# One fused attention and feed-forward block: its operations assigned to the engines and ordered anew

## The chip, the core and the metric

One core of one Trainium2 chip runs one program. Its five engines work through five queues of instructions of their own: TensorE (PE) multiplies, VectorE (DVE), ScalarE (ACT) and GpSimd (POOL) work element by element, and SyncE (SP) starts transfers. An instruction waits at the head of its queue until the semaphores that it names have been raised; what stands behind it waits with it. The metric is the time of one execution in microseconds (us).

## The reference, cut to what matters

x is 4 x 256 rows of 256, ctx 4 x 256 x 256; the three weights are 1024 x 256, 1024 x 256 and 256 x 1024.

```python
x = x + tanh(g_xattn[0]) * xattn(layernorm(x), ctx)
x = x + tanh(g_ffn[0]) * ffn(layernorm(x), w_gate, w_up, w_down, ln_weight)

def xattn(x, ctx):    # both rounded to fp8: x by row and 128 columns, ctx by 128 x 128 block
    return einsum('emk,enk->emn', quant_fp8_rows(x), quant_fp8_blocks(ctx))

def ffn(x, ...):      # weights rounded to -1, 0, 1 by their mean; rows rounded to 8 bits by their maximum
    h = silu(bit_linear(x, w_gate)) * bit_linear(x, w_up)
    h = ln_weight * h * rsqrt(mean(h * h) + eps)
    return bit_linear(h, w_down)
```

## The kernel before, in words

The 1024 rows of x are eight tiles t of 128 rows, two to a batch b; tiles 0 to 3 are the first half (i = 0) and 4 to 7 the second. Everything is in SBUF at once. The code is one block of small functions for each engine, and below them a list of calls. The order of these lists is the order of the queues, written out by hand; nothing else sets it. Many operations have a function of the same name on several engines, and only the list says which is used.

For each half, the mean and variance of every tile are taken (`x_stats`, `x_aggr`, VectorE), the tile is centred to `xc` (`centre_x`), the largest values of its rows (`x_amaxes`, `x_max`) and the roots (`root_1`, GpSimd) give a scale and its inverse (`x_invert`, tile x_inv), and `scale_x` multiplies (x_v). Three casts to fp8, `halve_x`, `small_x` and `low_x`, hold the value in parts, which TensorE adds up as it transposes them (`turn_x`); `move_x` takes the sum out of PSUM. ctx goes the same way (`ctx_amax`, `ctx_column_max`, `ctx_diagonal`, `ctx_clip`, `ctx_invert`, `scale_ctx`, `halve_ctx`, `small_ctx`, `low_ctx`, `turn_ctx`, `move_ctx`). `attn(t)` multiplies the two; `add_attn(t)` scales the products and adds x, which is x1.

The weights: `abs_sum` (ScalarE) and `weight_sum` (TensorE) give the mean, `round_weights` rounds to int16, `ternary` clips to -1, 0, 1, `turn_weights` transposes and `move_weights` takes the result out.

Then x1 is treated by batch as x was: `x1_stats`, `x1_aggr`, `centre_x1`, `row_amax2`, `row_max2`, `root_2`, `row_invert2`, `quant_2`, `turn_q2`, `move_q2`. For each tile follow the products `gate(t)` and `up(t)` on TensorE, silu on ScalarE (also called `gate`), their product h on VectorE (`gated`), the sum of squares (`square_sum`, ScalarE), the weighting of h by ln_weight (`weigh_h`, tile hw), the largest value of a row (`h_amax`), the scale (`root_3` on GpSimd, `row_max3`, `row_invert3`), the rounding to 8 bits (`quant_3`), the transpose (`turn_q3`, `move_q3`), the product with the down weights (`down`) and the sum with x1 (`residual`), which is stored.

h has three buffers, hw four, silu, q2 and q3 two each. The gate and up products have one PSUM buffer each: gate(t + 1) waits for silu(t), and up(t + 1) for h(t). In the kernel before GpSimd centres tiles 1, 6 and 7 of x and 2, 3, 4 and 6 of x1, weighs all eight h, rounds the down weights and quantises batch 3 of x1 and tile 3 of h.

Of the kernel before, what the change touches and what calls it, by code (L numbers as in the profile page):

```python
# [39 lines left out]
def flamingo_gated_block(  # L40
# [29 lines left out]
    with ExitStack() as stack:  # L70
# [76 lines left out]
        amax3 = sb("amax3", [P, T])  # L147
        m3 = sb("m3", [P, T, 2])
# [73 lines left out]
        s_wtern = sem("weight_ternary")  # L222
# [6 lines left out]
        s_pa = sem("attn_first_scaled")  # L229
# [25 lines left out]
        s_q3 = [sem(f"h_quantised{t}") for t in range(T)]  # L255
        s_q3p = sem("h_transposed")
        s_q3T = [sem(f"h_transposed_on_chip{t}") for t in range(T)]
        s_dmm = sem("down_products")
        s_y = sem("y_done")
# [6 lines left out]
        MIX = ()  # L266

# [6 lines left out]
        def wait_all(eng, sems, items):  # L274
            for n in items:
                eng.wait_ge(sems[n], 1)

        @block.sync
        def _(sp):
# [31 lines left out]
            for b in range(B - 1):  # L311
                sp.wait_ge(s_y, J * (b + 1))
                sp.dma_start(out_v[:, b], y[:, J * b:J * (b + 1), :]).then_inc(s_out, 16)
            for j in range(J):
                sp.wait_ge(s_y, T - J + j + 1)
                sp.dma_start(out_v[:, B - 1, j], y[:, T - J + j, :]).then_inc(s_out, 16)
# [3 lines left out]
        def _(pool):  # L320
# [118 lines left out]
            def add_x(t):  # L439
# [945 lines left out]
```

## Time and profile before

| | |
|---|---|
| median of 3 runs | 79.77 us (79.75 to 79.91) |
| the profiled execution | 79.86 us |
| its span, first to last instruction | 78.0 us |
| busy: PE, DVE, ACT, POOL | 48.7, 64.4, 55.2, 60.7 us |
| instructions of PE, DVE, ACT, POOL | 400, 160, 76, 88 |

A busy time is the sum over the span. A row of a timeline gives the start, the length, the engine, the line of the program, the operation, the tile written and the tiles read, the shapes and, in brackets, how long the engine had stood idle and which instruction ended that.

### The profile page before, as it was taken

How to read it: one execution, taken by the hardware profiler on the slowest of the kernel's cores; microseconds unless marked ns; L12 is line 12 of the kernel's file. 1: busy time of each engine (PE TensorE's matmuls, PEld its weight loads, DVE VectorE, ACT ScalarE, POOL GpSimd, SP SyncE). 2: the span in 40 equal slices, each digit the busy share in tenths (PEclk: the TensorE clock that was granted, in tenths of full speed). 3: DMA queues.
4: the chain of work that ended last, by engine and by line, in shares of the span. 5: the costliest groups of instructions: out<-in, count | busy, mean ns of one | idle time of the engine just before them, and what ended most of it. 6: DMA issues, size and time to landing. Idle time of an engine off the chain costs nothing.

```text
span 78.0 us, 1372 instructions
## 1 busy us (share of the span) xinstructions
PE 48.7 (62%) x400; PEld 33.3 (43%) x400; DVE 64.4 (82%) x160; ACT 55.2 (71%) x76; POOL 60.7 (78%) x88
## 2 busy tenths in 40 slices
PE   0000336596586388784199779578599887869660
PEld 0000023596475086540054336136185465757640
DVE  0288978959999998992999999988993999789940
ACT  6050286999999599740589899999869999892200
POOL 6857499499999238749579999999999999997300
PEclk9999999999999975899957999999999999999999
DMA  1899999995000000000000000000000003003042
GB/s 28 273 276 331 301 380 351 368 416 233 0 0 0 4 8 4 0 0 0 0 0 0 0 0 4 0 0 8 0 0 0 0 22 117 0 19 124 0 182 87
DMA packets 4859, 6.90 MB, mean 88 GB/s; under 512 B 244, under 2 KB 3572, under 8 KB 4852
## 3 DMA queue, kind: packets, MB, share of 16 engines
q1 hardware_dynamic: 4852, 6.82, 25.4%
q8 instruction: 3, 0.05, 0.3%
q14 instruction: 4, 0.03, 0.1%
HBM read 5.77 MB, written 1.05 MB: 87 GB/s over the span
## 4 chain that ended last, share of the span: by engine, by line
POOL 37%; DVE 27%; issue 21%; PE 5%; ACT 4%; DMA 3%; DVEq 0%; POOLq 0%
POOL hw L480 13%; DVE h L969 5%; POOL x1c L453 4%; POOL m L484 3%; DMA x_sb<-in_x_dram 3%; DVE amax L981 3%; POOL xc L349 3%; POOL m L449 3%; POOL x_v L356 2%; POOL c_v L365 2%; ACT wuT L614 2%; DVE x L905 2%; DVE x L911 2%; DVE w_int L864 2%; DVE xqT L869 1%
## 5 line engine op out<-in xcount | busy, mean ns | idle before, releaser
L480 POOL TENSOR_TENSOR hw<-h,lnw 128x1024 f32<-128x1024 f32 x8 | 18.1, 2274 | 0.0
L654 ACT ACTIVATE silu<-ps_g,row_scale 128x1024 f32<-128x1024 f32 x8 | 8.9, 1113 | 4.0 <-POOL row_scale L472 3.4
L981 DVE TENSOR_REDUCE amax<-hw 128x1 f32<-128x1024 f32 x8 | 9.6, 1214 | 1.9 <-POOL hw L480 1.9
L1255 PE MATMUL ps_g<-wgT,q2T 128*128 128x512 f16 x32 | 9.1, 410 | 3.1 <-ACT silu L654 2.7
L969 DVE SCALAR_TENSOR_TENSOR h<-ps_u,row_scale,silu 128x1024 f32<-128x1024 f32 x8 | 10.2, 1279 | 0.0
L1255 PE MATMUL ps_u<-wuT,q2T 128*128 128x512 f16 x32 | 8.7, 395 | 2.2 <-DVE h L969 2.2
L662 ACT ACTIVATE h_sq<-h 128x1025 f16<-128x1025 f32 x8 | 8.5, 1057 | 0.0
L670 ACT ACTIVATE q<-hw,inv 128x1024 f32<-128x1024 f32 x6 | 6.9, 1154 | 0.5 <-DVE inv L992 0.4
L1298 PE MATMUL ps_d<-wdT,q3T 128*128 128x256 f16 x48 | 6.2, 272 | 1.6 <-DVE y L1012 1.0
L1162 PE MATMUL ps_x<-ident_f,c_pmax 128*32 128x128 f32 x4 | 1.2, 414 | 9.3 <-DVE c_pmax L833 9.3
L570 ACT ACTIVATE xc<-x_sb,mv 128x256 f32<-128x256 f32 x4 | 2.0, 509 | 6.3 <-DVE mv L752 6.3
L349 POOL TENSOR_SCALAR xc<-x_sb,mv 128x256 f32<-128x256 f32 x3 | 4.1, 1371 | 2.4 <-DVE mv L752 2.3
L748 DVE BATCH_NORM_STATS2 bn<-x_sb 128x6 f32<-128x256 f32 x8 | 3.1, 401 | 3.4 <-DMA x_sb<-in_x_dram 3.4
L453 POOL TENSOR_SCALAR x1c<-x,mv 128x256 f32<-128x256 f32 x4 | 4.6, 1150 | 1.8 <-DVE mv L921 1.6
L1255 PEld LDWEIGHTS ps_g<-wgT,q2T 128*128 128x128 f16 x32 | 3.0, 101 | 6.8 <-issue 3.7
L1284 PE MATMUL ps_spare<-ident,q 128*128 128x128 f16 x64 | 4.9, 219 | 1.4 <-DVE q L999 0.8
L1298 PEld LDWEIGHTS ps_d<-wdT,q3T 128*128 128x128 f16 x48 | 4.4, 97 | 2.7 <-issue 1.3
L1255 PEld LDWEIGHTS ps_u<-wuT,q2T 128*128 128x128 f16 x32 | 3.0, 103 | 5.8 <-issue 3.7
L356 POOL TENSOR_TENSOR x_v<-xc,x_inv 128x1024 f32<-128x1024 f32 x2 | 4.2, 2121 | 1.5 <-DVE x_inv L776 1.5
L1284 PEld LDWEIGHTS ps_spare<-ident,q 128*128 128x128 f16 x64 | 4.1, 98 | 2.6 <-ACT q L670 1.1
L1229 PE MATMUL ps_spare<-ident,w_tern 128*128 128x128 f16 x48 | 3.5, 219 | 1.6 <-DVE w_tern L888 1.4
L484 POOL TENSOR_TENSOR m<-sumsq,half 128x1 f32<-128x1 f32 x8 | 4.5, 556 | 0.0
(121 smaller groups left out, 151.9 us busy)
## 6 DMA issues: line engine op xcount, KB each, us to landing
x_sb<-in_x_dram SPq DMA_DIRECT2D x4, 256.0 KB, 3.7
ctx_sb<-in_ctx_dram SPq DMA_DIRECT2D x2, 512.0 KB, 5.4
wg_sb<-in_L_ffn_w_gate_dram SPq DMA_DIRECT2D x1, 1024.0 KB, 8.6
wu_sb<-in_L_ffn_w_up_dram SPq DMA_DIRECT2D x1, 1024.0 KB, 11.0
wd_sb<-in_L_ffn_w_down_dram SPq DMA_DIRECT2D x1, 1024.0 KB, 12.1
out_dram<-y SPq DMA_DIRECT2D x3, 256.0 KB, 2.0
lnw<-in_L_ffn_ln_weight_dram SPq DMA_DIRECT2D x1, 512.0 KB, 9.9
out_dram<-y SPq DMA_DIRECT2D x2, 128.0 KB, 1.7
```

Of the source, the lines that this page charges most:

```text
L349: pool.tensor_scalar(xc[:, t, :], x_sb[:, t, :], mv[:, t, 0:1], -1.0, ALU.subtract, ALU.mult).then_inc(s_xc[t], 1)
L453: pool.tensor_scalar(x1c[:, t, :], x1[:, t, :], mv2[:, t, 0:1], -1.0, ALU.subtract, ALU.mult).then_inc(s_x1c[t], 1)
L480: pool.tensor_tensor(hw[:, t % HW_BUFS, :], h[:, t % 3, 0:F], lnw[:, :], ALU.mult).then_inc(s_hw[t], 1)
L484: pool.tensor_tensor(m3[:, t, 1:2], sumsq[:, t:t + 1], half[:, t:t + 1], ALU.pow).then_inc(s_rms, 1)
L654: act.activation(silu[:, t % 2, :], ps_g[:, :], ACT.Silu, scale=row_scale[:, t, GATE:GATE + 1]).then_inc(s_silu, 1)
L662: act.activation(h_sq[:, :], h[:, t % 3, :], ACT.Square, scale=Q_UNIT * F**-0.5, accum_out=sumsq[:, t:t + 1]).then_inc(s_sumsq, 1)
L670: act.activation(q3[:, t % 2, :], hw[:, t % HW_BUFS, :], ACT.Copy, scale=inv3[:, t, 0:1], bias=MAGIC).then_inc(s_q3[t], 1)
L969: dve.scalar_tensor_tensor(h[:, t % 3, 0:F], ps_u[:, :], row_scale[:, t, UP:UP + 1], silu[:, t % 2, :], ALU.mult, ALU.mult).then_inc(s_h, 1)
L981: dve.tensor_reduce(amax3[:, t:t + 1], hw[:, t % HW_BUFS, :], AX.X, ALU.max, apply_absolute_value=True).then_inc(s_amax3, 1)
L1255: last = pe.matmul(ps[:, c * BANK:(c + 1) * BANK], q2T[:, (t // J) % 2, t % J, k, :], wT[:, k, c * BANK:(c + 1) * BANK], start=(k == 0), s ...
L1284: last = pe.transpose(ps_q3T[t % 2][:, c * P:(c + 1) * P], low_half(q3[:, t % 2, c * P:(c + 1) * P]), ident[:, :])
L1298: pe.matmul(ps_down[t], q3T[:, t % 2, c, :], wdT[:, c, :], start=(c == 0), stop=False)
```

## The change

The operations are the same but for where and when they run. Functions that are no longer called are taken out, and each weight has its own semaphore for its clipped form, so that the three may come in any order. A few helpers for splitting a tile and for sharing the last sum are added with empty lists (`Y_SHARED`, `SPLIT`), so they do nothing here.

What goes elsewhere: the centring of x (1, 6 and 7 from GpSimd to ScalarE), the centring of x1 (1 from ScalarE to VectorE, 2, 3, 4 and 6 from GpSimd to ScalarE), `halve_ctx(0)` (ScalarE to VectorE), `ctx_diagonal(1)` and `move_x(0)` (VectorE to ScalarE), the rounding of the weights (gate from ScalarE to VectorE, up from VectorE to GpSimd, down from GpSimd to ScalarE), `quant_2` of batches 0 and 1 (ScalarE to GpSimd), `weigh_h(4)` (GpSimd to VectorE), `quant_3` of tiles 0 and 2 (ScalarE to GpSimd) and 3 (GpSimd to ScalarE), and `move_q3` of 2 and 7 (VectorE to ScalarE).

```diff
-        s_wtern = sem("weight_ternary")
+        s_wtern = [sem("gate_ternary"), sem("up_ternary"), sem("down_ternary")]
...
             x_amaxes(0)
-            ctx_amax(0)
             x_max(0)
             x_invert(0)
+            ctx_amax(0)
...
             h_amax(3)
-            gated(5)
-            row_max3(2)
+            weigh_h(4)
+            row_max3(3)
             residual(0)
```

The order of VectorE near the start, before: xc is the centred x, x_amax its largest values, c_pmax those of ctx, x_m and x_inv the scale of x and its inverse.

```order
L756 TENSOR_SCALAR xc<-x_sb,mv 128x256
L762 TENSOR_REDUCE x_amax<-xc 128x8
L833 TENSOR_REDUCE c_pmax<-ctx_sb 128x8
L769 SCALAR_TENSOR_TENSOR x_m<-x_amax,x_m 128x4x2
L776 RECIPROCAL x_inv<-x_m 128x12
```

The same place of VectorE's queue now:

```order
L718 TENSOR_SCALAR xc<-x_sb,mv 128x256
L724 TENSOR_REDUCE x_amax<-xc 128x8
L731 SCALAR_TENSOR_TENSOR x_m<-x_amax,x_m 128x4x2
L738 RECIPROCAL x_inv<-x_m 128x12
L772 TENSOR_REDUCE c_pmax<-ctx_sb 128x8
```

The reduction of ctx has moved behind the inverse of x.

ScalarE from the sum of the gate weights (w_junk<-wg_sb) to the transposed gate weights (wgT), before; xqT and cqT are the transposed x and ctx, w_int the rounded weights.

```order
L595 ACTIVATE w_junk,w_abs<-wg_sb 128x2048
L588 ACTIVATE c_parts<-c_v 128x1024
L595 ACTIVATE w_junk,w_abs<-wu_sb 128x2048
L602 ACTIVATE w_int<-wg_sb,w_inv 128x2048
L595 ACTIVATE w_junk,w_abs<-wd_sb 128x2048
L610 ACTIVATE cqT<-ps_u 128x1024
L614 ACTIVATE wgT<-ps_spare 128x1024 x2
```

The same stretch of ScalarE's queue now:

```order
L559 ACTIVATE w_junk,w_abs<-wg_sb 128x2048
L534 ACTIVATE xc<-x_sb,mv 128x256
L559 ACTIVATE w_junk,w_abs<-wu_sb 128x2048
L540 ACTIVATE c_diag<-ident_f,c_cmax 32x8
L570 ACTIVATE xqT<-ps_g 128x1024
L574 ACTIVATE cqT<-ps_u 128x1024
L559 ACTIVATE w_junk,w_abs<-wd_sb 128x2048
L546 ACTIVATE x_parts<-x_v 128x1024
L578 ACTIVATE wgT<-ps_spare 128x1024 x2
```

The halving of ctx and the rounding of the gate weights have left; a centring, the second diagonal and the move of x have come, and the move of ctx stands ahead of the sum of the down weights.

GpSimd in the last stage, from the weighting of tile 3 on, before: hw is the weighted h, q the rounded x1 or h, m the roots.

```order
L480 TENSOR_TENSOR hw<-h,lnw 128x1024
L489 TENSOR_SCALAR down_gain<-m,inv,w_unit 128x1
L463 TENSOR_SCALAR q<-x1c,inv 128x256 x2
L484 TENSOR_TENSOR m<-sumsq,half 128x1
L489 TENSOR_SCALAR down_gain<-m,inv,w_unit 128x1
L469 TENSOR_TENSOR x_unit<-m,inv 128x2
L472 TENSOR_TENSOR row_scale<-x_unit,w_unit 128x4
L480 TENSOR_TENSOR hw<-h,lnw 128x1024 x2
L484 TENSOR_TENSOR m<-sumsq,half 128x1
L497 TENSOR_SCALAR q<-hw,inv 128x1024
```

The same stretch of GpSimd's queue now:

```order
L449 TENSOR_TENSOR hw<-h,lnw 128x1024
L453 TENSOR_TENSOR m3<-sumsq,half 128x1
L432 TENSOR_SCALAR q2<-x1c,inv2 128x256 x2
L438 TENSOR_TENSOR x1_unit<-m2,inv2 128x2
L441 TENSOR_TENSOR row_scale<-x1_unit,w_unit 128x4
L458 TENSOR_SCALAR down_gain<-m3,inv3,w_unit 128x1
L466 TENSOR_SCALAR q3<-hw,inv3 128x1024
L449 TENSOR_TENSOR hw<-h,lnw 128x1024
L453 TENSOR_TENSOR m3<-sumsq,half 128x1
```

Where two weightings followed each other (tiles 4 and 5) one is left (tile 5), and a quantising of h (tile 2) stands ahead of it.

## Rows read from the trace of the kernel before

**Rows 1.** The page: busy time of each engine; the chain's shares.

```profile
PE 48.7 (62%) x400; PEld 33.3 (43%) x400; DVE 64.4 (82%) x160; ACT 55.2 (71%) x76; POOL 60.7 (78%) x88
POOL 37%; DVE 27%; issue 21%; PE 5%; ACT 4%; DMA 3%; DVEq 0%; POOLq 0%
```

**Rows 2.** The timeline of VectorE from 36 us: instructions that waited for GpSimd.

```profile
36.57 0.69 DVE L931 TENSOR_REDUCE amax<-x1c 128x2 f32<-128x512 f32 x1 [1.41 <-POOL x1c L453]
...
51.40 0.69 DVE L931 TENSOR_REDUCE amax<-x1c 128x2 f32<-128x512 f32 x1 [0.27 <-POOL x1c L453]
...
53.00 0.33 DVE L938 TENSOR_SCALAR m<-amax,m 128x1 f32<-128x1 f32 x2 [0.32 <-POOL m L449]
...
60.29 1.22 DVE L981 TENSOR_REDUCE amax<-hw 128x1 f32<-128x1024 f32 x1 [1.28 <-POOL hw L480]
...
67.35 1.22 DVE L981 TENSOR_REDUCE amax<-hw 128x1 f32<-128x1024 f32 x1 [0.40 <-POOL hw L480]
...
70.19 1.22 DVE L981 TENSOR_REDUCE amax<-hw 128x1 f32<-128x1024 f32 x1 [0.24 <-POOL hw L480]
```

**Rows 3.** The timeline of VectorE to 19 us.

```profile
6.07 1.22 DVE L762 TENSOR_REDUCE x_amax<-xc 128x8 f32<-128x1024 f32 x1 [0.37 <-POOL xc L349]
7.21 1.21 DVE L833 TENSOR_REDUCE c_pmax<-ctx_sb 128x8 f32<-128x1024 f32 x1
...
8.53 0.23 DVE L776 RECIPROCAL x_inv<-x_m 128x12 f32<-128x12 f32 x1
...
17.11 1.22 DVE L762 TENSOR_REDUCE x_amax<-xc 128x8 f32<-128x1024 f32 x1 [0.78 <-POOL xc L349]
18.25 0.68 DVE L826 TENSOR_SCALAR c_parts<-c_parts 128x1024 fp8e4<-128x1024 fp8e4 x1
```

**Rows 4.** The timeline of GpSimd: tile 6, a scaling of each half, the first weighting.

```profile
11.09 1.48 POOL L349 TENSOR_SCALAR xc<-x_sb,mv 128x256 f32<-128x256 f32 x1
12.55 1.89 POOL L365 TENSOR_TENSOR c_v<-ctx_sb,c_inv 128x1024 f32<-128x1024 f32 x1
...
23.56 2.34 POOL L356 TENSOR_TENSOR x_v<-xc,x_inv 128x1024 f32<-128x1024 f32 x1
...
42.01 2.35 POOL L480 TENSOR_TENSOR hw<-h,lnw 128x1024 f32<-128x1024 f32 x1
```

**Rows 5.** The timeline of ScalarE to 22 us.

```profile
4.30 1.04 ACT L570 ACTIVATE xc<-x_sb,mv 128x256 f32<-128x256 f32 x2 [2.30 <-DVE mv L752]
...
15.71 1.91 ACT L595 ACTIVATE w_junk<-wu_sb 128x2048 f16<-128x2048 f32 x1
...
21.41 1.00 ACT L610 ACTIVATE cqT<-ps_u 128x1024 f16<-128x1024 f32 x1
```

**Rows 6.** The load of the up weights: its issue (timeline of SyncE), its landing (page).

```profile
4.70 1.40 SPq L291 DMA_DIRECT2D wu_sb<-in_L_ffn_w_up_dram  x1
...
wu_sb<-in_L_ffn_w_up_dram SPq DMA_DIRECT2D x1, 1024.0 KB, 11.0
```

**Rows 7.** The timeline of VectorE: the first attention sum, the first h.

```profile
24.06 0.60 DVE L905 SCALAR_TENSOR_TENSOR x<-ps_u,gain,x_sb 128x128 f32<-128x128 f32 x2
...
39.61 1.28 DVE L969 SCALAR_TENSOR_TENSOR h<-ps_u,row_scale,silu 128x1024 f32<-128x1024 f32 x1
```

**Rows 8.** Groups by line and shape: busy us, mean ns | idle before.

```profile
L480 POOL TENSOR_TENSOR hw<-h,lnw 128x1024 f32<-128x1024 f32 x8 | 18.1, 2274 | 0.0
...
L1006 DVE COPY q3T<-ps_spare 128x512 f32<-128x512 f32 x3 | 2.0, 680 | 0.0
...
L999 DVE TENSOR_SCALAR q<-hw,inv 128x1024 f32<-128x1024 f32 x1 | 0.8, 754 | 0.0
```

**Rows 9.** TensorE: two of its timeline's gate products; the page's granted clock, forty slices.

```profile
33.99 1.04 PE L1255 MATMUL ps_g<-wgT,q2T 128*128 128x512 f16 x4
...
38.62 1.86 PE L1255 MATMUL ps_g<-wgT,q2T 128*128 128x512 f16 x4 [2.73 <-ACT silu L654]
...
PEclk9999999999999975899957999999999999999999
```

More of the change, by code:

```diff
@@ L255, in flamingo_gated_block @@
         s_q3 = [sem(f"h_quantised{t}") for t in range(T)]
+        s_q3Th = [sem(f"h_transposed_half_on_chip{c}") for c in range(2)]
         s_q3p = sem("h_transposed")
@@ L266, in flamingo_gated_block, with cols_of, scaled3 @@
         MIX = ()
+        Y_SHARED = ()
+        SPLIT = ()
+        def cols_of(c):
+            return slice(c * F // 2, (c + 1) * F // 2)
+        def scaled3(t):
+            return S3 * (t + 1) + (t in SPLIT)
         def fb(buf, r, k):
@@ L276, in wait_all, with wait_y @@
                 eng.wait_ge(sems[n], 1)
+        def wait_y(eng, t):
+            shared = t in Y_SHARED
+            eng.wait_ge(s_yp if shared else s_y, sum((m in Y_SHARED) == shared for m in range(t + 1)))
         @block.sync
@@ L1286, in turn_q3, with down_wait @@
                 last.then_inc(s_q3p, 1)
-            def down(t):
-                pe.wait_ge(s_q3T[t], 1)
+            def down_wait(t):
                 same = [n for n in range(t) if (n in DOWN_X) == (t in DOWN_X)]
-                if same:
-                    pe.wait_ge(s_y, same[-1] + 1)
+                if same and same[-1] in Y_SHARED:
+                    pe.wait_ge(s_ya, Y_SHARED.index(same[-1]) + 1)
+                elif same:
+                    wait_y(pe, same[-1])
                 elif t in DOWN_X:
@@ L1296, in down @@
                     pe.wait_ge(s_dsums, 1)
-                for c in range(FC):
+            def down(t):
+                if t in SPLIT:
+                    pe.wait_ge(s_q3Th[1], 1)
+                else:
+                    pe.wait_ge(s_q3T[t], 1)
+                    down_wait(t)
+                for c in range(FC // 2 if t in SPLIT else 0, FC):
                     pe.matmul(ps_down[t], q3T[:, t % 2, c, :], wdT[:, c, :], start=(c == 0), stop=False)
@@ L1331, in _ @@
             attn(7)
+            turn_q2(2)
             up(2)
             gate(3)
-            turn_q2(2)
             turn_weights(4)
+            turn_weights(5)
             up(3)
-            turn_weights(5)
             gate(4)
+            sum_down()
             up(4)
+            turn_q3(0)
             gate(5)
-            turn_q3(0)
-            sum_down()
             up(5)
+            down(0)
             turn_q2(3)
-            down(0)
             turn_q3(1)
             gate(6)
+            turn_q3(2)
             up(6)
+            gate(7)
             down(1)
-            gate(7)
-            turn_q3(2)
             up(7)
```

352 lines of the change are left out of this document (132 added, 220 removed).

## The prediction, made before the changed kernel was run

> **What bounds the kernel now.** I read the page's shares first, then VectorE's timeline with its idle times, then the start and the middle of GpSimd's and ScalarE's timelines, and last the slices of TensorE's clock. The shares [rows 1] show three engines nearly even, VectorE ahead (64.4 us, 82%), then GpSimd (60.7) and ScalarE (55.2). The chain that ended last belongs 37% to GpSimd and 27% to VectorE: the two hand the path to each other. VectorE's timeline says how. It is busy whenever it can be, and most of its pauses of any size end with a GpSimd instruction: 1.41 us for a centring of x1, then 0.27, 0.32, 1.28, 0.40 and 0.24, four of these six for a GpSimd product or root of the last stage and two for a centring [rows 2]. Near the start it is the same: both amax reductions of x wait for a centring on GpSimd, 0.37 and 0.78 us [rows 3]. So the question for the change is how far it takes GpSimd's work out of VectorE's way, and whether VectorE, ScalarE or TensorE then finds another thing to wait for. All my sums follow VectorE: I give how much sooner ("lead") each of five of its instructions starts. Starts of the changed kernel are estimates, made by adding the durations of this trace in the new order of each queue, with the next instruction of VectorE starting some 0.09 us before the end of the one ahead, as 7.21 against 6.07 + 1.22 shows [rows 3].
>
> **Step 1, the start: lead 1.3 us at x_inv(0).** Before, x_amax(0) starts at 6.07, when GpSimd's centring is done. Now ScalarE centres tiles 0, 1, 2 in a row from 4.30; a pair takes 1.04 [rows 5], so the third ends near 5.72 and x_amax(0) starts at 5.8. The ctx reduction of 1.21 us that stood between it and the inverse [rows 3] is moved behind the inverse. x_inv(0) then starts at 7.23 instead of 8.53: 0.28 of it from the centring, about 1.0 from the reorder. The moved reduction delays the ctx scales by nothing: they start their reduction at 7.4 in place of 7.21, but what used to stand behind them is further up.
>
> **Step 2, the ctx parts: lead 3.6 us at low_ctx(0).** Before, GpSimd centres tile 6 (1.48 us) between its two scalings, so c_v starts at 12.55 [rows 4]; low_ctx(0) is queued on VectorE behind x_amax(1), which waits for tile 7's centring, and starts at 18.25 [rows 3]. Now both centrings go to ScalarE, whose long sums of weights begin at the same time as before since they wait for loads, and c_v starts when c_inv is there, near 11.15. Halves, small and low parts follow each other on VectorE from 13.35: two instructions of 0.68 [rows 3], next one at 14.6. Two queues are passed: ScalarE loses a halving and takes three more centrings, of 0.52 each [rows 5].
>
> **Step 3, the first attention sum: lead 3.75 us at add_attn(0).** Here ScalarE ends the wait. The sum of the up weights cannot start before their load lands: issued at 4.70, landing 11.0 later [rows 6], so 15.7, where it also starts now (15.71, 1.91 long [rows 5]). Behind it stand, in the new order, the ctx diagonal (0.3), the move of x and the move of ctx (1.00 each, less the overlap [rows 5]), then two small products (0.4): 15.7 + 1.9 + 0.3 + 0.9 + 1.0 + 0.5 = 20.3. Before, add_attn(0) started at 24.06 [rows 7]. VectorE rounds and clips the gate weights in this time and is done near 19.2, so it idles 1.1 us, a wait that was not there. The rounding of the up weights on GpSimd (as long as the rounding it gives up) lies beside that and lands before its clip is due at 22.9.
>
> **Step 4, to the first h: the lead falls to 3.2 us at h(0).** Before, 39.61 - 24.06 = 15.55 us lie between add_attn(0) and h(0) [rows 7], 1.6 of them waits (1.41 in [rows 2] and a small one), so 13.95 is work. Moved into this stretch are two instructions as long as a c_parts of 0.68 [rows 3] (the clip of the up weights, a part of ctx) and two shorter ones (a centring of x1, an inverse): about +1.55. New waits: attn(4) comes late by 0.3, since ScalarE moves x and ctx of the second half just ahead of it, and attn(5) by 0.3, since it is now queued behind gate(0). 13.95 + 1.55 + 0.6 = 16.1, so h(0) starts at 20.3 + 16.1 = 36.4. GpSimd's four centrings of x1 are gone; three go to ScalarE and one to VectorE, and GpSimd's two quantisings of x1 fit where it waited.
>
> **Step 5, the eight tiles: lead 5.2 us at the last amax of h.** Before, from 39.61 to 70.19 [rows 2, 7]. Five waits of that stretch, 0.27 + 0.32 + 1.28 + 0.40 + 0.24 = 2.5, are for GpSimd. VectorE gains the weighting of tile 4 and loses the move of q3(2), a copy of 0.68 [rows 8], net 0.59 by issue. The trace has no such product of two SBUF tensors on VectorE; it lies between the quantising of the same size, 0.75 [rows 8], and the h product, 1.28 [rows 7]; I take 1.2, nearer to the latter, because a reduction of one element at a time also takes 1.22 [rows 2]. Net +0.6. Lead 3.2 + 2.5 - 0.6 = 5.1 to 5.2, if GpSimd is no longer waited for. Its own sum says that it just is not: before, it runs from the first weighting at 42.0 [rows 4] to the end of the last, for which VectorE starts at 70.19 [rows 2], with no idle time ahead of any weighting (the 0.0 in [rows 8]): 28.1 us. It loses one weighting, 2.27 on average [rows 8], and has two quantisings of h there in place of one and a centring, which is about even: 25.8. Its first weighting can start when h(0) is done, 36.4 + 1.28 = 37.7, so that ends at 63.5, and VectorE wants the last one at 70.19 - 5.2 = 65.0: 1.5 us to spare.
>
> **The tail** is equal: the last move of q3 goes to ScalarE, with about 0.6 us for 0.68, beside a TensorE that is busy with down(6).
>
> **The sum.** Profiled execution: 79.86 us, with a span of 78.0; the median is 79.77, 0.09 less. 79.86 - 5.2 = 74.7, span 72.8. By ends: small parts of 0.1 us that add up against me in step 4 and 5 (0.7), and a step 4 without its two new waits together with a cheaper product (0.6 + 0.5), give 73.5 to 75.4 for this case alone.
>
> **A rule against it.** GpSimd's x_v takes 2.34 us at 23.56, while VectorE runs a cast of ctx parts up to the start of add_attn(0) at 24.06 [rows 4, 7], where c_v, of the same form, takes 1.89 [rows 4]: GpSimd loses 0.45 there. The Trainium skill, GPSIMD Engine Reference, "Key points", says that GpSimd shares its SBUF interfaces with VectorE and contends with VectorE instructions in a two-port mode or with two SBUF inputs. By that rule the new product of tile 4 would hold GpSimd's work beside it; the trace agrees for the first kind and has no row of the second. The sum by rows is 74.7, with the rule's full 1.2 us as well, since that is less than GpSimd's 1.5.
>
> **Rivals.**
> (a) *TensorE at half clock when the first gate products run.* Four products take 1.04 at 33.99 and 1.86 at 38.62, after 2.7 us of waiting for silu, where the granted clock is five tenths in the slice from 39.0 (the 21st), the lower of the two levels (1.2 and 2.4 GHz) [rows 9]. In the new order TensorE has pauses of over a microsecond behind the weight and ctx transposes, and attn(5), for which VectorE waits, stands behind gate(0). Price 0.8, twice if up(0) is hit as well while VectorE waits: 75.5 to 76.3. For: the row; against: the first of the two, at full clock, also behind transposes and a pause or two.
> (b) *GpSimd stays the bound of the tiles.* If the seven weightings go at the slow end (2.37, +0.7 in all), the contended product costs its 1.2 and GpSimd pauses 0.8 for h or for an inverse, it ends 2.7 later, 1.2 more than it has to spare: 75.9. For: the chain of before; against: 2.27 is already an average under such contention.
> (c) *Slower than before: TensorE becomes the bound at half clock in the tiles.* gate, up and down of one tile are three sets of the same number of columns; at half clock each costs 0.82 more [rows 9], 2.5 per tile. The lead of 5.2 is gone at 2.1 tiles; with three tiles 74.7 + 7.5 = 82.2 less what VectorE's waits hide, say 80.5 to 82. For: TensorE waits more often when VectorE is always late; against: before, the clock is nine tenths or more in every slice from the 23rd on (42.9 us) [rows 9], and now the same work falls into less time.
>
> **How the numbers follow.** This forecast 0.62; (a) 0.18; (b) 0.14; (c) 0.06, of which 0.02 near the break-even point. So 74.7; from 73.5 to 76.8 holds the first case, (a) and (b) but for their outer ends, over 0.8. A measurement of this kernel tells about 0.2% from no change: faster 0.94, within 0.2% 0.02, slower 0.04.
>
> **What would show it.** Right: x_inv(0) near 7.2, low_ctx(0) near 14.6, add_attn(0) near 20.3 with a VectorE pause of about 1 us for TensorE (behind ScalarE's moves), h(0) near 36.4, the last amax near 65.0; VectorE busy close to 90% of a span near 72.8, GpSimd under 55 us. Wrong: VectorE pausing for a GpSimd weighting over 1 us in the tiles (b), a granted clock near half between 32 and 37 us (a), or waits for products in the tiles (c). A c_v later than 12, or the weight sum later than 15.7, would undo steps 2 and 3.

## The result and the profile after

The changed kernel takes 75.37 us (median; 74.85 to 75.44) against 79.83 before; the ratio of the means is 0.9427, 95% interval 0.9384 to 0.9471. Forecast were 74.7 us and a range of 73.5 to 76.8. The profiled execution took 75.38 us, span 73.6. All starts below are from profiled executions; a difference of times under 0.3 us is within the interval of the changed kernel, so the smaller verdicts rest on rows.

The page of the changed kernel, busy time and chain, as in [rows 1], and the load of the up weights, as in [rows 6]:

```profile
PE 48.7 (66%) x400; PEld 33.4 (45%) x400; DVE 63.3 (86%) x159; ACT 55.7 (76%) x80; POOL 54.8 (74%) x85
DVE 30%; PE 18%; DMA 15%; issue 15%; POOL 8%; ACT 6%; SPq 5%; DVEq 0%; POOLq 0%; ACTq 0%
...
wu_sb<-in_L_ffn_w_up_dram SPq DMA_DIRECT2D x1, 1024.0 KB, 11.1
```

GpSimd had 37% of the chain before and has 8% now. In its place stand TensorE and a load: the chain now starts with the load of the up weights, whose sum on ScalarE holds back the first attention sum.

The timeline of VectorE, in the order of [rows 3], [rows 7] and [rows 2] (start us, us, engine, line, operation, in brackets the idle time ahead and what ended it):

```profile
5.76 1.22 DVE L724 TENSOR_REDUCE x_amax<-xc 128x8 f32<-128x1024 f32 x1 [0.23 <-ACT xc L534]
...
7.30 0.23 DVE L738 RECIPROCAL x_inv<-x_m 128x12 f32<-128x12 f32 x1
...
14.69 0.68 DVE L765 TENSOR_SCALAR c_parts<-c_parts 128x1024 fp8e4<-128x1024 fp8e4 x1
...
20.36 0.61 DVE L830 SCALAR_TENSOR_TENSOR x<-ps_u,gain,x_sb 128x128 f32<-128x128 f32 x2 [1.09 <-PE ps_u L1120]
...
25.05 0.96 DVE L754 TENSOR_SCALAR x_parts<-x_parts 128x1024 fp8e4<-128x1024 fp8e4 x1
...
33.90 0.61 DVE L830 SCALAR_TENSOR_TENSOR x<-ps_spare,gain,x_sb 128x128 f32<-128x128 f32 x2 [0.77 <-PE ps_spare L1120]
...
37.12 1.28 DVE L878 SCALAR_TENSOR_TENSOR h<-ps_u,row_scale,silu 128x1024 f32<-128x1024 f32 x1
...
55.06 1.66 DVE L886 TENSOR_TENSOR hw<-h,lnw 128x1024 f32<-128x1024 f32 x1
56.65 0.20 DVE L896 TENSOR_SCALAR m<-amax,m 128x1 f32<-128x1 f32 x1
...
65.73 1.21 DVE L890 TENSOR_REDUCE amax<-hw 128x1 f32<-128x1024 f32 x1
```

None of the waits of [rows 2] is left. Two waits for TensorE are new, at 20.36 and 33.90; and the product that VectorE took over, at 55.06, takes 1.66 us.

GpSimd's timeline, its scaling of ctx as in [rows 4] and the stretch beside VectorE's product:

```profile
11.23 2.20 POOL L378 TENSOR_TENSOR c_v<-ctx_sb,c_inv 128x1024 f32<-128x1024 f32 x1 [1.48 <-DVE c_inv L790]
...
54.54 1.12 POOL L466 TENSOR_SCALAR q<-hw,inv 128x1024 f32<-128x1024 f32 x1
55.62 2.97 POOL L449 TENSOR_TENSOR hw<-h,lnw 128x1024 f32<-128x1024 f32 x1
...
63.07 2.37 POOL L449 TENSOR_TENSOR hw<-h,lnw 128x1024 f32<-128x1024 f32 x1
```

ScalarE's timeline where [rows 5] stood, with the wait for ctx of the second half:

```profile
15.80 1.91 ACT L559 ACTIVATE w_junk<-wu_sb 128x2048 f16<-128x2048 f32 x1 [0.58 <-DMA wu_sb<-in_L_ffn_w_up_dram]
...
17.90 1.00 ACT L570 ACTIVATE xqT<-ps_g 128x1024 f16<-128x1024 f32 x1
18.80 1.00 ACT L574 ACTIVATE cqT<-ps_u 128x1024 f16<-128x1024 f32 x1
...
32.31 1.02 ACT L574 ACTIVATE cqT<-ps_g 128x1024 f16<-128x1024 f32 x1 [0.68 <-PE ps_g L1084]
```

TensorE's timeline, the transposes of the second half and the first gate products, and the page's granted clock in forty slices, as in [rows 9]:

```profile
26.71 2.72 PE L1084 MATMUL ps_spare<-ident,x_parts 128*128 128x128 f16 x24 [1.52 <-DVE x_parts L749]
29.56 2.72 PE L1084 MATMUL ps_g<-ident,c_parts 128*128 128x128 f16 x24
...
33.88 1.04 PE L1163 MATMUL ps_g<-wgT,q2T 128*128 128x512 f16 x4
...
PEclk9999999999999955569999999999999999999999
```

Each set of 24 transposes takes 2.72 us, at a granted clock of five and six tenths (the lower of the two levels, 1.2 and 2.4 GHz), after TensorE had stood idle for 1.52 us. The first gate products run at 1.04, the higher level.

GpSimd's weightings, the group that answers to [rows 8] (busy us, mean ns, idle before):

```profile
L449 POOL TENSOR_TENSOR hw<-h,lnw 128x1024 f32<-128x1024 f32 x7 | 16.8, 2397 | 0.3 <-DVE h L878 0.3
```

| instruction of VectorE | start before | forecast | start after | lead forecast | lead measured |
|---|---|---|---|---|---|
| x_inv(0) | 8.53 | 7.23 | 7.30 | 1.3 | 1.23 |
| low_ctx(0) | 18.25 | 14.6 | 14.69 | 3.6 | 3.56 |
| add_attn(0) | 24.06 | 20.3 | 20.36 | 3.75 | 3.70 |
| h(0) | 39.61 | 36.4 | 37.12 | 3.2 | 2.49 |
| last amax of h | 70.19 | 65.0 | 65.73 | 5.2 | 4.46 |
| end (time of the execution) | 79.86 | 74.7 | 75.38 | 5.2 | 4.48 |

So in this execution everything that was missed, 0.7 us, was missed between add_attn(0) and h(0). The tiles, the stretch from h(0) to the last amax, shrank from 30.58 to 28.61 us, by 1.97, as forecast (5.2 - 3.2).

### The profile page after: what moved, and what is told of

Same layout as the page of the kernel before. It is cut to its first block, busy times and chain, and to the rows that moved or that the text cites. A ratio compares the mean times of both kernels' runs of the same rounds, so it can differ in the third digit from the quotient of the medians.

```text
span 73.6 us, 1375 instructions
## 1 busy us (share of the span) xinstructions
PE 48.7 (66%) x400; PEld 33.4 (45%) x400; DVE 63.3 (86%) x159; ACT 55.7 (76%) x80; POOL 54.8 (74%) x85
## 4 chain that ended last, share of the span: by engine, by line
DVE 30%; PE 18%; DMA 15%; issue 15%; POOL 8%; ACT 6%; SPq 5%; DVEq 0%; POOLq 0%; ACTq 0%
DMA wu_sb<-in_L_ffn_w_up_dram 15%; DVE amax L890 6%; DVE x L830 5%; DVE x L836 4%; PE ps_g L1084 4%; PE ps_spare L1084 4%; POOL hw L449 3%; DVE h L878 3%; ACT cqT L574 3%; PE ps_u L1163 3%; SPq L298 2%; DVE bn L842 2%; POOL q L466 2%; PE ps_spare L1192 1%; PE ps_g L1163 1%
## 5 line engine op out<-in xcount | busy, mean ns | idle before, releaser
L449 POOL TENSOR_TENSOR hw<-h,lnw 128x1024 f32<-128x1024 f32 x7 | 16.8, 2397 | 0.3 <-DVE h L878 0.3
L1163 PE MATMUL ps_u<-wuT,q2T 128*128 128x512 f16 x32 | 8.2, 378 | 2.2 <-DVE h L878 2.2
L1163 PE MATMUL ps_g<-wgT,q2T 128*128 128x512 f16 x32 | 8.2, 379 | 0.5 <-ACT silu L610 0.3
L626 ACT ACTIVATE q<-hw,inv 128x1024 f32<-128x1024 f32 x5 | 5.8, 1150 | 0.4 <-DVE inv L901 0.4
L378 POOL TENSOR_TENSOR c_v<-ctx_sb,c_inv 128x1024 f32<-128x1024 f32 x2 | 4.4, 2216 | 1.7 <-DVE c_inv L790 1.7
L634 ACT ACTIVATE q3T<-ps_spare 128x512 f32<-128x512 f32 x7 | 4.1, 592 | 1.7 <-PE ps_spare L1192 1.7
L534 ACT ACTIVATE xc<-x_sb,mv 128x256 f32<-128x256 f32 x7 | 3.3, 499 | 2.1 <-DVE mv L714 2.1
```

The costliest lines, as they stand in the source:

```text
L378: pool.tensor_tensor(c_v8[:, cs, :].rearrange("p r (k d) -> p r k d", k=K), ctx_sb[:, cs, :].rearrange("p r (k d) -> p r k d", k=K), c_inv ...
L449: pool.tensor_tensor(hw[:, t % HW_BUFS, :], h[:, t % 3, 0:F], lnw[:, :], ALU.mult).then_inc(s_hw[t], 1)
L626: act.activation(q3[:, t % 2, :], hw[:, t % HW_BUFS, :], ACT.Copy, scale=inv3[:, t, 0:1], bias=MAGIC).then_inc(s_q3[t], 1)
L1163: last = pe.matmul(ps[:, c * BANK:(c + 1) * BANK], q2T[:, (t // J) % 2, t % J, k, :], wT[:, k, c * BANK:(c + 1) * BANK], start=(k == 0), s ...
```

## The experiments

Each kernel below is the changed one with one edit (e7, e10 and e11 with two or three together), but for e6, which is the kernel before with one edit. Ratios are to the kernel before; "tiles" is the time from h(0) to the last amax in the profiled execution. The last column is the ratio's difference from 0.9427, times 79.86 us. e0 was timed beside e1 to e3; beside the later ones ran only the kernel before, so differences of 0.3 us and less count for little there.

| run | ratio, 95% interval | add_attn(0) | h(0) | tiles | against the changed kernel, us |
|---|---|---|---|---|---|
| changed kernel | 0.9427, 0.9384 to 0.9471 | 20.36 | 37.12 | 28.61 | |
| e0, the same again | 0.9424, 0.9395 to 0.9453 | 20.68 | 36.95 | 28.64 | 0.0 |
| e1, ctx reduction first | 0.9499, 0.9462 to 0.9536 | 20.89 | 37.82 | 28.61 | +0.6 |
| e2, product back on GpSimd | 0.9546, 0.9517 to 0.9575 | 19.68 | 36.66 | 29.69 | +1.0 |
| e3, move of x first | 0.9398, 0.9369 to 0.9427 | 19.68 | 36.99 | 28.62 | -0.2 |
| e4, 52 extra products | 0.9493, 0.9460 to 0.9525 | 20.51 | 36.77 | 28.62 | +0.5 |
| e5, GpSimd waits | 0.9406, 0.9382 to 0.9430 | 20.63 | 36.89 | 28.62 | -0.2 |
| e7, e3 and e4 | 0.9528, 0.9496 to 0.9561 | 20.15 | 36.76 | 28.61 | +0.8 |
| e8, 13 extra products | 0.9403, 0.9374 to 0.9432 | 20.91 | 37.18 | 28.64 | -0.2 |
| e9, product sooner | 0.9392, 0.9370 to 0.9415 | 20.23 | 36.52 | 28.53 | -0.3 |
| e10, e3, e8 and e9 | 0.9392, 0.9348 to 0.9436 | 19.90 | 36.72 | 28.52 | -0.3 |
| e11, e3 and e9 | 0.9368, 0.9342 to 0.9394 | 19.73 | 36.55 | 28.53 | -0.5 |

**e0: the changed kernel again.**

> The changed kernel as it is, timed beside the three below on one chip. Both theories: 75.4 us (74.8 to 75.5 as in its first runs), so that differences of 0.3 us can be told.

It gave 75.36 us, ratio 0.9424. The profiled execution shows what varies by itself. add_attn(0) came 0.32 later: 0.11 of that because the up weights' sum started at 15.91 in place of 15.80, and 0.20 because the first two attention products took 0.58 us in place of 0.38, at a granted clock of 0.50 (the lower level). And turn_ctx(1), the second set of 24 transposes, took 1.50 us in place of 2.72. TensorE's timeline, then VectorE's:

```profile
20.06 0.58 PE L1120 MATMUL ps_u<-cqT,xqT 128*128 128x256 f16 x2 [1.39 <-ACT cqT L574]
...
27.03 2.72 PE L1084 MATMUL ps_spare<-ident,x_parts 128*128 128x128 f16 x24 [1.72 <-DVE x_parts L749]
29.88 1.50 PE L1084 MATMUL ps_g<-ident,c_parts 128*128 128x128 f16 x24
```

```profile
35.22 0.61 DVE L830 SCALAR_TENSOR_TENSOR x<-ps_spare,gain,x_sb 128x128 f32<-128x128 f32 x2
```

With that, add_attn(4) did not wait. add_attn(5), the row at 35.22, did: VectorE was free from 35.09, and attn(5), behind gate(0), ended at 35.18. From add_attn(0) to h(0) passed 16.27 us, not 16.76. So the 0.77 us wait of the first profile belongs to executions in which the lower clock lasts through both sets, and no experiment below is judged by that wait alone.

**e1: the ctx reduction back ahead of the inverse of x.** Step 1 gave the reorder about 1.0 us of lead at x_inv(0).

```diff
             x_amaxes(0)
+            ctx_amax(0)
             x_max(0)
             x_invert(0)
-            ctx_amax(0)
```

> One reorder undone: the reduction of ctx stands ahead of the scale of x again, as before the change. Theory 1 (step 1's lead matters, through GpSimd): x_inv(0) 1.1 us later, x_inv(1) too, GpSimd's scaling and rounding of the up weights end near 23.7 in place of 22.8, and VectorE's clip of the up weights, which starts at 23.04 now, waits until then: 0.7 us later at the end, 76.1 us. Theory 2 (the load of the up weights and ScalarE set add_attn(0), so that the lead of step 1 is spent in VectorE's wait of 1.09 us there): add_attn(0) stays at 20.4 and the time is 75.4, within 0.2.

It costs 0.6 us. VectorE's timeline: the reduction waits for its load, x_inv(0) comes at 8.92 in place of 7.30, low_ctx(0) at 16.04 in place of 14.69.

```profile
7.59 1.22 DVE L772 TENSOR_REDUCE c_pmax<-ctx_sb 128x8 f32<-128x1024 f32 x1 [0.48 <-DMA ctx_sb<-in_ctx_dram]
...
8.92 0.23 DVE L738 RECIPROCAL x_inv<-x_m 128x12 f32<-128x12 f32 x1
...
20.89 0.61 DVE L830 SCALAR_TENSOR_TENSOR x<-ps_u,gain,x_sb 128x128 f32<-128x128 f32 x2 [0.32 <-PE ps_u L1120]
...
24.17 0.69 DVE L813 TENSOR_SCALAR w_tern<-w_int 128x2048 f16<-128x2048 int16 x1 [0.52 <-POOL w_int L415]
```

At add_attn(0) the edit is covered: that wait only shrinks, from 1.09 to 0.32, and the 0.5 us by which add_attn(0) comes later are those by which the up weights' sum began later in this execution (16.33, not 15.80). The cost is the new wait of 0.52 us, with 0.09 of lost overlap 0.61, for GpSimd's rounding of the up weights, which stands behind the late second x_v: from add_attn(0) to h(0) passed 16.93 us, 0.66 more than in e0. (It is 0.17 more than in the first profile, because add_attn(4) waited 0.31 here and 0.77 there.) That is the size of the ratio's 0.6, against 0.7 expected; that the reorder is hidden altogether falls.

**e2: the weighting of tile 4 back on GpSimd.**

```diff
 # GpSimd
             quant_3(2)
+            weigh_h(4)
             weigh_h(5)
 # VectorE
             h_amax(3)
-            weigh_h(4)
             row_max3(3)
```

> One part undone: the weighting of tile 4 goes back to GpSimd, ahead of tile 5's. Theory 1 (GpSimd would bound the tiles with it): GpSimd gets 2.4 us more, less the 0.6 by which tile 5's is stretched now, so its last weighting ends near 67.2 in place of 65.4; VectorE is 1.66 us faster but waits; the last amax starts near 67.2 in place of 65.7: 76.9 us. Theory 2 (GpSimd has room, 1.5 us by the prediction's sum, and VectorE alone is the bound): VectorE loses 1.66 us of work and the time falls to 74.0 or stays.

It costs 1.0 us, in the tiles (29.69 against 28.61). One row of VectorE's timeline shows where:

```profile
57.55 1.22 DVE L891 TENSOR_REDUCE amax<-hw 128x1 f32<-128x1024 f32 x1 [2.08 <-POOL hw L449]
```

The mechanism is the one expected and the size is smaller. VectorE is given back its product, 1.59 us from its start to the next instruction's, and waits 2.08 in its place, with another 0.09 for the start that can no longer lie under the end of the instruction ahead: +0.58. The other 0.5 lies in three rows behind it: row_max3(3) now stands right behind the amax that it reads and starts after its end (53.49 + 1.20, start 54.80: 0.20 later than with the product between), row_max3(4) waits for GpSimd's root, which ends at 59.98 (start 60.02: 0.14), and the last amax waits for GpSimd's last weighting, which ends at 66.32 (start 66.35: 0.13). GpSimd bounds the tiles again.

**e3: ScalarE moves x ahead of the sum of the up weights.** By step 3 the move stood behind that sum and held back add_attn(0).

```diff
             centre_x(7)
+            move_x(0)
             abs_sum(UP)
             ctx_diagonal(1)
-            move_x(0)
             move_ctx(0)
```

> ScalarE moves the first half of x out of PSUM ahead of the sum of the up weights, in the 0.58 us in which it waits for their load. Theory 1 (step 3: ScalarE's queue behind that load ends VectorE's wait): the move of ctx ends 0.5 us sooner, the sum of the up weights 0.4 later, add_attn(0) starts near 19.9 in place of 20.36 and the end comes 0.3 to 0.5 sooner: 75.0. Theory 2 (the 0.5 us is lost again in the wait for attn(4) at 33.9, which low_ctx(1) and the transposes set): under 0.15 at the end. Rival: the later sum of the up weights delays the rounding on GpSimd, 0 to 0.3 slower.

add_attn(0) comes 0.68 sooner, h(0) 0.13 sooner, and the time falls by 0.2 us, which is within the interval. VectorE's timeline names the two waits that took the rest:

```profile
19.68 0.61 DVE L830 SCALAR_TENSOR_TENSOR x<-ps_u,gain,x_sb 128x128 f32<-128x128 f32 x2 [0.40 <-PE ps_u L1120]
22.89 0.69 DVE L813 TENSOR_SCALAR w_tern<-w_int 128x2048 f16<-128x2048 int16 x1 [0.43 <-POOL w_int L415]
33.77 0.61 DVE L830 SCALAR_TENSOR_TENSOR x<-ps_spare,gain,x_sb 128x128 f32<-128x128 f32 x2 [0.77 <-PE ps_spare L1120]
```

The wait at 22.89 is again for GpSimd's rounding of the up weights, the one at 33.77 again for the transposes at the lower clock. e2 shows the same without this edit: there the up weights landed sooner (their sum starts at 14.94), add_attn(0) also came at 19.68, and the clip of the up weights waited 0.60 us for the rounding.

**e4: TensorE kept busy in its pauses.** 52 products of 128 columns, which nothing reads, fill TensorE's pauses between 22 and 29 us.

```diff
             weight_sum(DOWN)
+            keep_busy(16)
             attn(3)
             turn_weights(2)
             turn_weights(3)
+            keep_busy(24)
             turn_x(1)
+            keep_busy(12)
             turn_ctx(1)
```

> 52 products of 128 columns that nobody reads are added to TensorE's queue in its pauses between 22 and 29 us (16 ahead of attn(3), 24 ahead of turn_x(1), 12 ahead of turn_ctx(1)). Theory 1 (the wait of 0.77 us for attn(4) is TensorE at half clock: turn_x(1) and turn_ctx(1) take 2.72 us each there, 1.50 at full clock): both near 1.5, turn_ctx(1) ends near 30.9, ScalarE moves ctx right behind x, add_attn(4) starts as soon as VectorE is free, near 33.0, and the time falls by 0.5 to 0.8: 74.7. Theory 2 (the wait is low_ctx(1), queued late on VectorE, and ScalarE's two moves; the clock hides): the wait stays above 0.5 and the time at 75.4.

The granted clock stays at nine tenths or more in all slices but the last, both sets of transposes take 1.50 us, add_attn(4) does not wait, and h(0) comes at 36.77. Its last instruction on VectorE starts at 70.61, 0.34 sooner than in the changed kernel. Yet it is 0.5 us slower. The page shows what is behind that, at the very end (queue, packets, MB; then the last stores with their median time to landing):

```profile
q8 instruction: 4, 0.07, 0.4%
...
out_dram<-y SPq DMA_DIRECT2D x2, 128.0 KB, 2.5
```

The changed kernel has three transfers of instructions and lands these stores in 1.7 us; here there are four, and the stores take 2.5. The DMA queues from 66 us on show one of the four beside the last stores, where the changed kernel has none:

```profile
q8 instruction: 1, 0.02, 0.4%
```

Neither theory gave a slower kernel. Whether the number of instructions did it, or TensorE's work, this run leaves open; e8 tells the two apart.

**e5: GpSimd's weighting of tile 5 waits for VectorE's of tile 4.** If the two products shut each other out, separating them should shorten VectorE's.

```diff
             quant_3(2)
+            pool.wait_ge(s_hw[4], 1)
             weigh_h(5)
```

> One wait is added: GpSimd starts the weighting of tile 5 only when VectorE has done that of tile 4, so the two no longer run at once. Theory 1 (they slow each other: VectorE's product takes 1.66 us and GpSimd's 2.97 where the others take 2.37): VectorE's takes 1.2 to 1.35, GpSimd's 2.4 and ends at about the same time; the time falls by 0 to 0.4: 75.1. Theory 2 (1.66 us is what this product takes on VectorE): 1.66 stays, GpSimd's ends up to 0.9 later and the time rises by up to 0.5: 75.8.

GpSimd's product falls from 2.97 to 2.00 us, but ends no sooner: at 58.59 as before, in tiles that began 0.23 sooner. VectorE's does not fall (1.67), and the tiles stay at 28.62. GpSimd's timeline says why:

```profile
54.31 1.12 POOL L466 TENSOR_SCALAR q<-hw,inv 128x1024 f32<-128x1024 f32 x1
56.59 2.00 POOL L449 TENSOR_TENSOR hw<-h,lnw 128x1024 f32<-128x1024 f32 x1 [1.16 <-DVE hw L887]
```

VectorE's product runs from 54.84 to 56.51, so quant_3(2) is still beside it until 55.43. From there to its end are 1.08 us: a product that began only when GpSimd was done would look like this. The edit took away the wrong neighbour. The 0.2 us by which the run is faster is not from here, since the tiles are as long as before.

**e6: the kernel before, with only the weighting of tile 4 on VectorE.**

```diff
 # GpSimd
-            weigh_h(4)
             weigh_h(5)
 # VectorE
             row_max3(3)
+            weigh_h(4)
             h_amax(4)
```

> The kernel before with one part of the change alone: the weighting of tile 4 runs on VectorE, ahead of its amax. Theory 1 (before, VectorE waits for GpSimd's weightings at tiles 4, 6 and 7, 1.28 + 0.40 + 0.24 us): VectorE does the product in the wait of 1.28, the two later waits go since GpSimd is 2.3 us sooner, and the time falls by 0.5 to 0.9: 79.1. Theory 2 (only the whole change pays, since the chain changes over to VectorE at once): within 0.2 of 79.8.

A gain of 0.5 us or more, or no change, was expected, and the ratio is 1.0047 (1.0031 to 1.0062): a loss of 0.4 us. VectorE's and then GpSimd's timeline at that place:

```profile
58.92 2.60 DVE L976 TENSOR_TENSOR hw<-h,lnw 128x1024 f32<-128x1024 f32 x1
```

```profile
58.44 2.00 POOL L480 TENSOR_TENSOR hw<-h,lnw 128x1024 f32<-128x1024 f32 x1 [0.51 <-issue]
60.40 1.54 POOL L484 TENSOR_TENSOR m<-sumsq,half 128x1 f32<-128x1 f32 x1
```

Here GpSimd's product comes first and takes its 2.00 us; VectorE's, begun 0.48 later, takes 2.60 and ends 1.08 after GpSimd's product. Then GpSimd's root of a single column, 0.56 before, takes 1.54 and ends 0.42 after VectorE's. In each pair the later one does its work after the earlier one's end. The wait of 1.28 us in [rows 2] is replaced by a product that is itself a wait. The gain of the change in the tiles is therefore not had by this part alone, but in an order in which the two do not meet for long.

**e7: e3 and e4 together.**

> Both at once on the changed kernel: the early move of x (75.16 us alone, against 75.36 beside it) and the extra products on TensorE. Theory 1 (two waits in a row, each of which hides the gain of the other's removal): 74.2 to 74.5, more than the two alone together. Theory 2 (they are independent, or the clock does not matter): 74.5 to 75.2.

Both theories missed: 76.17 us, 1.0 above the upper end of theory 2 and 1.7 above that of theory 1. h(0) comes at 36.76, no sooner than in e4, with add_attn(0) at 20.15 and a 0.23 us wait for GpSimd's rounding; and the end is e4's once more, four instruction transfers and last stores that take 2.9 us.

**e8: the clock held with 13 products in place of 52.** They have 512 columns each and stand at the same three places (4, 6 and 3).

```diff
+                    pe.matmul(ps_g[:, 0:4 * P], ident[:, :], xqT[:, 0:2, :, :].rearrange("p t k m -> p (t k m)"),
+                              start=True, stop=True)
```

> The changed kernel with 13 extra products of 512 columns (nothing reads them) in TensorE's pauses between 21.6 and 29.5 us: 4 ahead of attn(3), 6 ahead of turn_x(1), 3 ahead of turn_ctx(1). The run with 52 extra products of 128 columns held the clock (turn_x(1) and turn_ctx(1) 1.50 us each, add_attn(4) without a wait, h(0) at 36.77) and yet took 75.75 us, with four instruction transfers in place of three and stores that landed in 2.3 to 2.7 us in place of 1.7. Theory 1 (the number of instructions did that, through one more instruction transfer at the end): with 13 in place of 52 there are again three transfers and the stores land in 1.7 us, the clock is held as well, and what the tiles gain at their start reaches the end: 74.8 to 75.1 us against 75.37. Theory 2 (work of TensorE in the pauses costs elsewhere, whatever the number of instructions): stores slow again, 75.5 to 75.9 us. Theory 3 (13 products do not hold the clock): turn_x(1) and turn_ctx(1) keep 2.72 us each and the time is 75.2 to 75.5.

Both sets of transposes take 1.50 us, there are three instruction transfers again, and the stores land in 1.7:

```profile
q8 instruction: 3, 0.05, 0.3%
...
out_dram<-y SPq DMA_DIRECT2D x2, 128.0 KB, 1.7
```

So e4's loss came with the number of instructions; the columns are the same (13 x 512, 52 x 128). The gain is less clear: the ratio of 0.9403 is 0.2 us below the changed kernel's, inside its interval. In this execution the clock fell ahead of the added products, the first of which starts at 23.51: the first attention products took 0.58 us, as in e0, and with the up weights' sum at 16.14 add_attn(0) came at 20.91. From add_attn(0) to h(0) pass 16.27 us, exactly as in e0, which held no clock. In that stretch the clock is worth 0.5 us in an execution where both sets fall to the lower level, and nothing in one where the second does not.

**e9: VectorE's product ahead of the amax of tile 3.** It then meets only GpSimd's short operations.

```diff
             row_invert3(2)
+            weigh_h(4)
             h_amax(3)
-            weigh_h(4)
             row_max3(3)
```

> The changed kernel with one exchange on VectorE: weigh_h(4) ahead of h_amax(3) in place of behind it. It then starts near 53.9 us, beside GpSimd's short operations (53.8 to 54.5, of 2 to 4 elements per partition) and the start of quant_3(2), and no longer beside hw(5). Theory 1 (VectorE's product of two SBUF tiles and GpSimd's long operations shut each other out, which is why it took 1.66 us and hw(5) 2.97): the product takes 1.1 to 1.3 us, hw(5) 2.0 to 2.4 and ends about 0.6 us sooner (58.0), the h_amax that follow come 0.4 sooner, and the time is 74.8 to 75.1 us against 75.37. Theory 2 (the product takes 1.66 us whatever runs beside it, and hw(5) 2.97 because it stands behind quant_3(2)): both durations stay, and the time is 75.3 to 75.5.

The durations are those of mutual exclusion. VectorE's timeline, then GpSimd's:

```profile
53.35 1.20 DVE L886 TENSOR_TENSOR hw<-h,lnw 128x1024 f32<-128x1024 f32 x1
54.47 1.21 DVE L890 TENSOR_REDUCE amax<-hw 128x1 f32<-128x1024 f32 x1
55.79 0.21 DVE L896 TENSOR_SCALAR m<-amax,m 128x1 f32<-128x1 f32 x1
...
56.38 1.20 DVE L890 TENSOR_REDUCE amax<-hw 128x1 f32<-128x1024 f32 x1
57.65 1.28 DVE L878 SCALAR_TENSOR_TENSOR h<-ps_u,row_scale,silu 128x1024 f32<-128x1024 f32 x1
```

```profile
53.46 1.15 POOL L441 TENSOR_TENSOR row_scale<-x_unit,w_unit 128x4 f32<-128x4 f32 x1
...
55.99 2.00 POOL L449 TENSOR_TENSOR hw<-h,lnw 128x1024 f32<-128x1024 f32 x1
```

The product takes 1.20 and hw(5) 2.00 us; and a GpSimd product of four elements per partition, 0.20 elsewhere, takes 1.15, to the end of VectorE's product at 54.55. Theory 2 of this run falls. The time, 75.02, lies where theory 1 put it, but not for its reason: the tiles are only 0.08 us shorter (28.53). Of the 0.46 us that the product gave up, VectorE pauses 0.11 ahead of the 55.79 row and 0.07 ahead of the 57.65 row, and loses 0.09 of overlap at each: 0.36. The rest of the 0.3 us stems from an h(0) at 36.52, ahead of the edit, and is not this edit's.

**e10 and e11: what helped, together.** e11 has the edits of e3 and e9, e10 those of e3, e8 and e9.

> The changed kernel with three edits together: weigh_h(4) ahead of h_amax(3) on VectorE (alone 75.02 us), 13 unread products of 512 columns in TensorE's pauses (alone 75.31), ScalarE's move_x(0) ahead of abs_sum(UP) (alone 75.16, with add_attn(4) then waiting 0.77 us for the transposes at half clock). Theory 1 (what move_x gains at add_attn(0), up to 0.7 us, was lost at add_attn(4) to the clock): with the clock held, h(0) comes 0.4 to 0.6 us sooner than in the changed kernel (36.5 or sooner), and with 0.35 us of the exchange on VectorE in the tiles the time is 74.3 to 74.6. Theory 2 (the 0.43 us wait of the up clip for GpSimd's rounding of the up weights takes it back, whatever the clock): as the exchange alone, 74.9 to 75.1.

> The changed kernel with two edits: weigh_h(4) ahead of h_amax(3) on VectorE, and ScalarE's move_x(0) ahead of abs_sum(UP); no extra products. Theory 1 (the two act in different stages and add): 75.37 less 0.35 less 0.2 us, 74.7 to 74.9. Theory 2 (the gain ahead of the tiles is taken back by the half clock and the rounding of the up weights): 75.0 to 75.1. Beside the kernel with the 13 products it shows what holding the clock is worth.

e10 gave 74.90 us, e11 74.82. In e10 the clock was held in every slice; yet both took 16.82 us from add_attn(0) to h(0), and both waited 0.44 us for GpSimd's rounding of the up weights (e10's row of VectorE):

```profile
23.10 0.69 DVE L813 TENSOR_SCALAR w_tern<-w_int 128x2048 f16<-128x2048 int16 x1 [0.44 <-POOL w_int L415]
```

In e11 the second set of transposes took 1.94 us and add_attn(4) still did not wait. So e10's theory 1 falls: what e3 gains at add_attn(0) is taken back at the up clip, whatever the clock. e11 is the best kernel of this study, at a ratio of 0.9368 (0.9342 to 0.9394) and some 0.5 us faster than the change as it was made; its interval overlaps that of the changed kernel's first runs in the last 0.001 and lies just below e0's. The time is the one of its theory 1, but the rows do not bear that theory out: h(0) at 36.55 is no sooner than in e9 (36.52), which lacks e3's edit, and the tiles are e9's. Of the 0.5 us the rows assign only the 0.08 in the tiles to an edit. The rest lies ahead of h(0), which starts anywhere from 36.52 to 37.12 in the changed kernel, e0, e2, e5 and e9, all the same up to there.

## Why the prediction was right, and where it was not

**What bounds the kernel: right.** The waits of [rows 2] and [rows 3] for GpSimd were the lever. With GpSimd's centrings and one weighting out of VectorE's way the last amax comes 4.46 us sooner. Two parts of that have a price from a run, the reorder 0.6 (e1) and the weighting 1.0 (e2); the moved centrings and roundings were not undone by themselves, so their share is read from the rows and not shown. VectorE is busy 86% of the span, where close to 90% was forecast.

**Steps 1 to 3: right to 0.1 us each in the first profile**, with the new 1.1 us wait at add_attn(0) (1.09) and its cause: the move of ctx ends near 19.8, behind the sum of the up weights that waits for their load. e3 confirms the cause: with the move of x ahead of the sum, the wait falls to 0.40. c_v took 2.20 and not 1.89 [rows 4] without harm. How near it came is in part luck: in e0 the three start at 7.41, 14.81 and 20.68, the last 0.4 late, half of it by the lower clock on the first attention products, which step 3 does not weigh. e1 tests step 1: the reorder counts, but for 0.6 us at the end, since at add_attn(0) that very wait covers it.

**Step 4 missed by 0.7 us: its term "+1.55 of work" was 0.5 too small, and its "new waits" went another way.** Forecast were 13.95 + 1.55 + 0.6 = 16.1; measured 16.76, and 16.27 in e0. In the first profile one wait took the place of the two of 0.3 that I named: 0.77 us at add_attn(4), worth 0.73 beside e0's rows, while attn(5) cost nothing. The mechanism that I gave for it, ScalarE's late moves, is right one step on: ScalarE's move of ctx itself waited 0.68 for turn_ctx(1). I had priced the transposes at the higher clock; in this execution both sets ran at the lower one, at 2.72 in place of 1.50 us. The sign stood in [rows 9]: the 15th to 17th slices (27.3 to 33.2 us) have seven, five and eight tenths, and the two sets that lie there took longer than 1.50 before the change too:

```profile
27.57 1.98 PE L1176 MATMUL ps_g<-ident,c_parts 128*128 128x128 f16 x24 [0.72 <-DVE c_parts L826]
...
29.91 2.40 PE L1176 MATMUL ps_spare<-ident,x_parts 128*128 128x128 f16 x24 [0.36 <-ACT wuT L614]
```

In e0 it is the other way round: nothing at add_attn(4), and 0.22 at add_attn(5) (0.13 idle and 0.09 of overlap) for attn(5) behind gate(0), as forecast. So the term for the waits is one that comes and goes between executions, 0.73 or 0.22 against 0.6. What stays is the work: 16.76 - 0.73 and 16.27 - 0.22, 16.0 in both, in place of 15.5. Of this 0.28 is one cast of x_parts, 0.96 us at 25.05 where the same form took 0.68, beside GpSimd's second c_v (it took 0.95 in e0 and e9 too). Most of the rest is overlap: two aggregates (30.00, 37.01) and a row maximum (32.11) now stand right behind the instruction whose result they read, and start after its end in place of 0.09 ahead of it.

**Step 5: right in its sum by luck, as two errors of half a microsecond cancel.** For the tiles 2.0 us of gain were forecast, 1.97 came. The product cost 1.59 by issue in place of 1.1, since it met GpSimd's quantising. Against that, each of the five waits taken away is worth about 0.09 more than its idle time, because an instruction that waits cannot begin under the end of the one ahead: 5 x 0.09 = 0.45. VectorE's own windows agree (us, busy us and count, granted clock, DMA share, GB/s), before and then after:

```profile
39.61:70.19 30.58, 27.82 (x58) 0.96 0.03 11
```

```profile
37.12:65.73 28.61, 28.30 (x57) 1.00 0.03 11
```

Idle time falls from 2.76 to 0.31 us, 2.45 less; busy time rises by 0.48; the difference is the 1.97. GpSimd's 1.5 us to spare was 0.3: its last weighting ends at 65.44, and the amax that needs it starts at 65.73. Its first weighting began 0.84 later than forecast (38.54), its work took 26.9 in place of 25.8, chiefly the 2.97 us product, and VectorE came 0.73 later. It held, by a small margin.

**The rule weighed there held.** The profile's own rows: GpSimd's 0.20 us operation took 1.15 beside VectorE's product (e9), and VectorE's product 2.60 beside GpSimd's (e6). The Trainium skill, GPSIMD Engine Reference, "Key points", says that GpSimd contends with VectorE instructions that have two SBUF inputs; the trace agrees. The sum gave GpSimd room for 1.2 us of it, and 0.97 was taken.

**The tail: right.** 9.67 us from the last amax to the end before, 9.65 after.

**The rivals.** (a) had the right cause and the wrong place: the lower clock fell on the transposes, and in e0 on the first attention products, not on the first gate products (1.04). (b) did not come about, but for a margin of 0.3 us in place of 1.5; e2 shows its price, 1.0. (c) did not: the granted clock in the tiles was 1.00.

## What to carry to other kernels

Before an elementwise product of two SBUF tiles is moved from GpSimd to VectorE, look at what GpSimd runs at that moment, and put the product beside its shortest operations; moving it alone to a place beside a long one made the kernel before slower. When a wait is taken away, look for what is late next, and at what stands behind it: here 1.6, 0.7 and 0.46 us at one place were worth 0.6, 0.2 and 0.1 at the end. Count a removed wait with the overlap that returns, and price transposes after a pause of TensorE at both clock levels.

## What the runs showed of the hardware that was not expected

- VectorE's product of two SBUF tiles and whatever GpSimd does beside it exclude each other nearly in full. The one that comes later does its work after the other has ended: VectorE's took 1.20, 1.66 and 2.60 us (e9, the changed kernel, e6), GpSimd's 2.00 or 2.97, and a GpSimd operation of four elements per partition 1.15 in place of 0.20.
- 52 more products on TensorE brought one more transfer of instructions (four in place of three), and the last stores then took 2.5 to 2.9 us to land in place of 1.7, in e4 and in e7. 13 products of four times the columns did not. In e4 and in e7 one of the four falls after 66 us, beside the last stores, where the changed kernel has none. That this transfer itself slows the stores is my reading; nothing was run that moves it elsewhere.
- The clock of the same program differs between executions: the second set of 24 transposes took 2.72, 1.50, 2.12 and 1.78 us in the changed kernel, e0, e2 and e9, none of which edits that place. The first two attention products took 0.38 us in the changed kernel and 0.58 in e0. Length alone does not tell the level: the first half's set of x, at 11.82, took 2.72 us as well, with the granted clock at 1.00 in that stretch, and no run here shows why.
